# Second top-p step: first group's first sums on VectorE, second group's look within the walk's units, the walk's operand reloaded by quarters; first step: five chords instead of four

## The chip, the core and the metric

One core of a Trainium2 chip runs the whole program in one launch. Its engines run side by side and meet through semaphores: TensorE (PE, with its weight loads PEld), VectorE (DVE), ScalarE (ACT), GpSimd (POOL) and SyncE (SP), which here issues transfers. The metric is the device time of one execution in microseconds (us), lower is better; times quoted are medians of several executions.

## What is computed

Four graph layers follow one another on 2048 nodes with 512 features. The change lies in the second one, which makes two steps of a top-p attention beside a walk on a fixed adjacency:

```python
for s in range(STEPS):                      # STEPS = 2
    logits = (Xa @ W1) @ W2 @ (Xa @ W3).T
    # per row: keep the largest probabilities until their sum reaches P_TOP = 0.9,
    # softmax over what is kept
    A  = top_p_softmax(logits, P_TOP)
    Xf = R @ Xf                              # R = S / row sums of S
    Xa = A @ Xa
    Z  = Z + (Xf @ U1s[s] + Xa @ U2s[s])
```

## The kernel before

`top_attention` (L1374) runs once per step: the first call with `probes` = 4, `pull` = 0.4, `spare` = 5.0, the second with `last` = True and 3, 0.1, 8.0. The 2048 rows are 16 tiles of 128 rows, in four groups of four (`G` = 4). Two buffers `E[v]` hold a group's logits and then exponentials.

**A group.** PE computes the logits (L1647, L1649), ACT copies them out (L1761, L1763), DVE finds each row's eight largest (`heads`, L2068), ACT takes exponentials with their sums (`exps`, L1769 to L1773). Then DVE searches, row by row in all partitions at once, for the threshold above which the exponentials sum to 0.9 of the total (`search`). It keeps a bracket (`under`, `over`) of thresholds and sums. A `chord` (L1942 to L1951) places a new threshold between the two ends, and `narrow` sums what lies above it: four passes over 128x2048 on L1917, one per tile, and eight small operations. `probes` is the count of chords. `aim` (L1986 to L1993) sets a last threshold a little above the goal, and `single_out` goes through the group again: four passes on L2006, four maxima of eight on L2013, and some twenty small operations which pick the exact threshold if at most eight values lie between. `any_unresolved` (last operation L2053) reads back a flag over all rows of the group. If any row is unsettled, a second `single_out` runs for the group (from L2097, L2102 is its last preparation). At last L2121 masks the four tiles; each gives PE its signal `masked`.
PE then turns each masked tile (`turn_weights`, L1666, 16 transposes, copied by ACT on L1819) and multiplies (`values`, L1701).

**The second step's look.** So that DVE starts with a good guess, the second step has ACT look ahead: ACT takes a logarithm of the sums (L1778), POOL's `spreads` and `guess` (L1601 to L1617) and ACT work out a threshold (piece 0 on L1785, piece 1 on L1788 to L1793), and then ACT computes the sum above it for each tile by a Relu and a Sign pass (L1796, L1798; pieces 2 to 5), and puts it together (L1802, L1805; piece 6): `PIECES` = 7 pieces. DVE's `take_first` (from L1968) waits for that.

**The walk.** R @ Xf is done in units: one unit w multiplies one 128-row block of the adjacency (`edges`, 512 KB, two buffers) by a half of the features held in SBUF as three bf16 parts (`XW`, 3 MB, four quarters of four blocks): 48 matmuls on L1727 into one of four PSUM banks. 16 units are one pass. ACT copies the sum out (L1872), POOL adds the second term (L1581 or L1593) and stores it; in passes 0 and 1 (here called heavy units) ACT and POOL also split the result into three parts (L1879, L1588, L1862, L1568) and store them. The first step does pass 0, 16 units, all in group 0. The second does passes 1 to 3, 48 units, spread over its groups as `UNITS[1]` = (22, 9, 9, 8); they fill PE while DVE searches. Here w counts the units of one step. The first eight (`FIRST`) come before the second group's logits.

**Order.** All queues are written out by hand. SP issues for each unit its edges (waits for unit w-2 of PE) and then the second term `added` (waits for POOL's sum of unit w-2); the edges of unit w+1 stand behind that. At w = 16 and 32 it first waits for the whole pass and issues the four quarters of `XW`; `Xa` (4 MB) is issued after all 22 units of group 0. On ACT, group 0's look is spread over its first seven units; group 1's exponentials and all seven pieces stand behind unit 21 in one block, ahead of group 0's copies of turned weights; the looks for groups 2 and 3 are spread over the units of groups 1 and 2, one piece behind each, behind the exponentials.

## Time and profile before

| what | value |
|---|---|
| median of three runs | 3573.35 us (3569.66 to 3577.48) |
| profiled execution, its own time | 3569.51 us |
| its span, first to last instruction | 3567.8 us |
| mean granted clock of TensorE | 0.958 |
| busy share of the span: PE, DVE, ACT, POOL | 90%, 66%, 43%, 12% |
| first top-p step | about 970 to 1570 us of the span |
| second top-p step | about 1578 to 2180 us and its last products |

The page gives each engine's busy time; the time between is idle time before some instruction, and the trace names the engine or transfer that released it. In a timeline each line is an instruction or several alike in a row: start, duration, engine, source line, operation, tiles, count, and in square brackets the idle time just before and its releaser. "issue" means that the profile shows no releaser.

### The profile page before, as it was taken

The page shows a single profiled execution, that of the slowest core. Times are in us where ns is not written, and L with a number is a line of the kernel's source. Part 1 is how long each engine was busy: PE and PEld are TensorE (multiplying, and loading weights), DVE is VectorE, ACT ScalarE, POOL GpSimd, SP SyncE. Part 2 cuts the span into 40 slices and gives each one's busy share as a digit, 9 for nine tenths or more (in the row PEclk, how much of TensorE's full clock was granted, in tenths as well). Part 3 has the DMA queues.
Part 4 walks back from the last instruction along what each step waited for, and adds up shares of the span by engine and source line. Part 5 has one row for each costly group of instructions (what it writes and reads, how often), then busy time and mean ns, then how long its engine had stood idle before and what let it go on. Part 6 is the DMA issues. An engine that isn't in the chain of part 4 may idle for free. (4 is left out here: it accounts for less than half of the span.)

```text
span 3567.8 us, 71785 instructions
## 1 busy us (share of the span) xinstructions
PE 3201.3 (90%) x30598; PEld 2246.4 (63%) x30598; DVE 2338.5 (66%) x3516; ACT 1548.5 (43%) x2264; POOL 420.8 (12%) x613
## 2 busy tenths in 40 slices
PE   8799999979777999979499898779999799899999
PEld 5699999944355444437456655458998667444444
DVE  7788988735388887215889891869999733233332
ACT  4667777635443233135434511257777433111111
POOL 0200000012143000005203211310000000000000
PEclk9899999999998999989799999889999899999999
DMA  7541211143252000024412321821110321111110
GB/s 277 165 148 42 54 42 48 24 149 125 92 184 94 24 18 18 18 74 146 159 39 85 119 68 46 322 80 43 31 46 25 104 84 44 74 62 62 62 62 33
DMA packets 206364, 302.52 MB, mean 85 GB/s; under 512 B 116048, under 2 KB 133328, under 8 KB 198752
## 3 DMA queue, kind: packets, MB, share of 16 engines
q1 hardware_dynamic: 179296, 210.08, 18.4%
q0 software_dynamic: 26768, 88.10, 6.4%
q8 instruction: 229, 3.75, 0.4%
q14 instruction: 71, 0.58, 0.1%
HBM read 200.42 MB, written 96.67 MB: 83 GB/s over the span
## 5 line engine op out<-in xcount | busy, mean ns | idle before, releaser
L1701 PE MATMUL o<-Xa,WT 128*128 128x512 f32 x1024 | 446.8, 594 | 0.0
L538 ACT ACTIVATE M<-arow,fac 128x2048 bf16<-128x2048 f32 x192 | 372.2, 1995 | 142.6 <-PE room L716 142.3
L1018 PE MATMUL room<-R,above 128*128 128x195 bf16 x2048 | 402.4, 248 | 16.2 <-DVE under L941 13.3
L716 PE MATMUL room<-R,M 128*128 128x66 bf16 x12288 | 390.1, 193 | 9.5 <-issue 9.1
L716 PEld LDWEIGHTS room<-R,M 128*128 128x128 bf16 x12288 | 387.8, 97 | 10.5 <-issue 9.9
L1727 PE MATMUL zps<-XW,edges 128*128 128x256 bf16 x3072 | 344.6, 276 | 41.7 <-DMA edges<-tiles_dram 29.1
L1727 PEld LDWEIGHTS zps<-XW,edges 128*128 128x128 bf16 x3072 | 303.4, 99 | 85.7 <-issue 41.7
L1701 PEld LDWEIGHTS o<-Xa,WT 128*128 128x128 f32 x1024 | 193.8, 191 | 240.7 <-issue 240.7
L871 ACT ACTIVATE above<-arow,fac 128x1024 bf16<-128x1024 f32 x256 | 277.0, 1138 | 90.8 <-PE room L1018 89.4
L1917 DVE SCALAR_TENSOR_TENSOR below<-E,th 128x2048 bf16<-128x2048 f32 x128 | 308.8, 2467 | 1.1
L614 DVE TENSOR_TENSOR M<-M,adjT 128x2048 bf16<-128x2048 bf16 x192 | 227.6, 1219 | 69.7 <-ACT M L538 69.7
L1018 PE MATMUL room<-R,under 128*128 128x195 bf16 x1472 | 259.8, 249 | 0.0
L2824 PE MATMUL zps<-hT,qT 128*128 128x512 f32 x512 | 233.8, 601 | 8.0 <-DMA qT<-q_dram 5.6
L2844 PE MATMUL o<-V,eT 128*128 128x512 f32 x512 | 222.4, 592 | 0.0
L1018 PEld LDWEIGHTS room<-R,above 128*128 128x128 bf16 x2048 | 201.8, 99 | 28.0 <-issue 19.0
L699 PE MATMUL room_all<-R,adjT 128*128 128x99 bf16 x4096 | 195.3, 211 | 9.7 <-DVE R L608 8.0
L699 PEld LDWEIGHTS room_all<-R,adjT 128*128 128x128 bf16 x4096 | 192.9, 99 | 10.5 <-DVE R L608 8.6
L2068 DVE MAX8 head<-E 128x8 f32<-128x2048 f32 x32 | 72.7, 2289 | 173.5 <-ACT E L1761 151.9
L2902 DVE SCALAR_TENSOR_TENSOR z<-zps,row,a 128x2048 f32<-128x2048 f32 x16 | 37.6, 2351 | 226.5 <-PE zps L2824 226.5
L2844 PEld LDWEIGHTS o<-V,eT 128*128 128x128 f32 x512 | 96.0, 190 | 114.8 <-issue 114.8
L938 DVE TENSOR_TENSOR above<-above,adjT 128x2048 bf16<-128x2048 bf16 x128 | 156.2, 1220 | 17.1 <-ACT above L871 16.2
L2824 PEld LDWEIGHTS zps<-hT,qT 128*128 128x128 f32 x512 | 95.2, 193 | 111.8 <-issue 102.2
(417 smaller groups left out, 5299.1 us busy)
## 6 DMA issues: line engine op xcount, KB each, us to landing
edges<-tiles_dram SPq DMA_DIRECT2D x64, 512.0 KB, 3.8
arow<-arow_dram SPq DMA_DIRECT2D x24, 1024.0 KB, 5.1
raw<-in_adj SPq DMA_DIRECT2D x16, 1024.0 KB, 6.9
a<-in_adj SPq DMA_DIRECT2D x16, 1024.0 KB, 6.9
XW<-parts SPq DMA_DIRECT2D x16, 768.0 KB, 7.8
x<-in_x SPq DMA_DIRECT2D x32, 256.0 KB, 6.0
seq_dram<-seq POOLq DMA_DIRECT2D x32, 256.0 KB, 4.4
seq<-seq_dram SPq DMA_DIRECT2D x128, 64.0 KB, 4.1
```

The source lines that it names most:

```text
L538: nc.scalar.activation(M[(NT * h + j) % NM][:], arow[h % 2][:], ACT.Relu, bias=fac[:, 5, j, h:h + 1], scale=STEEP) \
L614: ins = nc.vector.tensor_tensor(M[(NT * h + j) % NM][:], M[(NT * h + j) % NM][:], adjT[:, j, :], ALU.min)
L699: ins = nc.tensor.matmul(acc_all[k][:, t % PER_ALL], adjT[:, j, cols(t, P)], R[:, slot, j, :, 1, :], start=(j == 0 and t % PER_ALL == 0), ...
L716: ins = nc.tensor.matmul(acc[k][:, t % PER].rearrange("p v w -> p (v w)"), M[(NT * h + j) % NM][:, cols(t, P)], R[:, slot, j, p].rearrange ...
L871: nc.scalar.activation(above[jp % NB][:, v, :], arow[h % 2][:, half * NH:(half + 1) * NH], ACT.Relu, bias=fac[:, 5, 2 * jp + v, h:h + 1], ...
L938: nc.vector.tensor_tensor(above[m][:], above[m][:], edge, ALU.min).then_inc(mask_done, 1)
L1018: ins = nc.tensor.matmul(acc[k][:, side].rearrange("p q w -> p (q w)"), mask, rows.rearrange("p q w -> p (q w)"), start=(j == 0 and n == 0 ...
L1701: ins = nc.tensor.matmul(o[:], WT[u % 2][:, j, :], Xa[:, j, :], start=(j == 0), stop=(j == NT - 1))
L1727: ins = nc.tensor.matmul(zps[:, b, 0:HALF_D], edges[b % 2][:, j, :], XW[:, j, p, :], start=(j + p == 0), stop=(j == NT - 1 and p == PARTS ...
L1917: ins = nc.vector.scalar_tensor_tensor(out=junk[u], in0=Ev[:, u, :], scalar=th[:, u:u + 1], in1=Ev[:, u, :], op0=ALU.is_ge, op1=ALU.mult, ...
L2824: ins = nc.tensor.matmul(zps[:, n * 512:(n + 1) * 512], qT[u][:, k, :], kT[:, k, n * 512:(n + 1) * 512], start=(k == 0), stop=(k == KC - 1))
L2844: ins = nc.tensor.matmul(o[:], eT[:, j, :], V[:, j, :], start=(j == 0), stop=(j == NT - 1))
```

## The change

- **First step**: `probes` is 5 instead of 4.
- **Second step, group 0**: ACT runs pieces 0 and 1 of the look ahead of unit 0 and nothing more of it; DVE computes the first sums itself, with one `sum_above` at the threshold that ACT and POOL worked out. ACT's units 0 to 7 carry no pieces. POOL's `spreads` and `guess` stand ahead of unit 0.
- **Second step, group 1**: exponentials and logarithm are moved on ACT from behind unit 21 to behind unit 14, and the seven pieces stand one behind each of units 15 to 21. POOL's `spreads` stands ahead of unit 15 and its `guess` behind it.
- **Walk's operand**: in the second step SP issues the edges of a pass's first unit, then the four quarters of `XW`, then that unit's `added`. The quarters 0 to 2 wait for `parts_used`, which PE raises in the last unit of a pass behind blocks 3, 7 and 11; quarter 3 waits for the end of the pass.
- `Xa` is issued behind the transfers of unit 7 instead of unit 21.

```diff
--- before.py
+++ after.py
@@ -1419,6 +1419,7 @@
         edges_loaded, added_loaded, onward_stored, split_stored = (
             [pr.sem(f"{n}{u}") for u in range(2)] for n in ("edges_loaded", "added_loaded", "onward_stored", "split_stored"))
         parts_loaded = [pr.sem(f"parts_loaded{q}") for q in range(4)]
+        parts_used = pr.sem("parts_used")
         walk_done, walk_read, walk_added, onward_done, high_done, rest_done, mid_done, low_done = (pr.sem(n) for n in (
             "walk_done", "walk_read", "walk_added", "onward_done", "high_done", "rest_done", "mid_done", "low_done"))
         parts_dram, base_dram, parts2_dram, onward_dram, edges_dram, walked_dram = walks
@@ -1477,10 +1478,8 @@
                         one(PASS0 + v, 4 * i + b, 4 * i + (b - NT * v), 2 * i + b // 2, b)
                 lo = end
 
-        def units_written_out(lo, hi, one, before=None):
+        def units_written_out(lo, hi, one):
             for w in range(lo, hi):
-                if before and w % NT == 0:
-                    before(PASS0 + w // NT)
                 one(PASS0 + w // NT, w, w % NT, w // 2, w % 4)
 
         FIRST, PIECES = (8 if last else 0), G + 3
@@ -1492,14 +1491,16 @@
                 sp.dma_start(Xa[:], xa_dram.rearrange("(t p) n -> p t n", p=P)).then_inc(x_loaded, 16)
 
             def load_parts(s):
-                if s > PASS0:
-                    sp.wait_ge(walk_done, NT * (s - PASS0) + 2)
                 if s == 3:
                     for u in range(2):
                         sp.wait_ge(split_stored[u], 16 * NT // 2)
                         sp.wait_ge(onward_stored[u], 16 * NT // 2)
                 src = (parts_dram if s < 2 else parts2_dram)[s % 2]
                 for q in range(4):
+                    if s > PASS0 and q < 3:
+                        sp.wait_ge(parts_used, 3 * (s - PASS0 - 1) + q + 1)
+                    elif s > PASS0:
+                        sp.wait_ge(walk_done, NT * (s - PASS0) + 2)
                     sp.dma_start(XW[:, cols(q, 4)].rearrange("p t q n -> p t (q n)"),
                                  src[cols(q, 4 * P), :].rearrange("(t p) n -> p t n", p=P)).then_inc(parts_loaded[q], 16)
 
@@ -1507,6 +1508,8 @@
                 u = b % 2
                 sp.wait_ge(walk_done, w + 1)
                 sp.dma_start(edges[u][:].rearrange("p j n -> p (j n)"), edges_dram[cols(t, P), :]).then_inc(edges_loaded[u], 16)
+                if last and t == 0:
+                    load_parts(s)
                 sp.wait_ge(walk_added, w + 1)
                 half = slice((s % 2) * HALF_D, (s % 2 + 1) * HALF_D)
                 sp.dma_start(added[u][:], (base_dram if s < 2 else onward_dram)[cols(t, P), half]).then_inc(added_loaded[u], 16)
@@ -1522,11 +1525,12 @@
                 load_xa()
             for g in range(NG):
                 if last:
-                    units_written_out(until(g - 1), until(g), load_unit, load_parts)
+                    units_written_out(until(g - 1), max(until(g - 1), FIRST), load_unit)
+                    if g == 0:
+                        load_xa()
+                    units_written_out(max(until(g - 1), FIRST), until(g), load_unit)
                 else:
                     units(sp, until(g - 1), until(g), load_unit)
-                if g == 0 and last:
-                    load_xa()
                 if g == 0 and not last:
                     sp.wait_ge(walk_done, NT + 2)
                     for s, u in zip((u0s, u1s), us):
@@ -1619,16 +1623,16 @@
             if last:
                 link_guess = Link(pool, order_guess)
             for g in range(NG):
+                look_at = (until(g - 1) if g else until(0) - PIECES) if last and g < NG - 1 else None
+                if last and g == 0:
+                    spreads(0, 0, link_guess)
+                    guess(0, 0, link_guess)
                 for w in range(until(g - 1), until(g)):
-                    at = w - until(g - 1)
-                    if last and at == 0 and g < NG - 1:
-                        spreads(g + (g > 0), (g + (g > 0)) % 2, link_guess)
+                    if w == look_at:
+                        spreads(g + 1, (g + 1) % 2, link_guess)
                     unit(PASS0 + w // NT, w, w % NT, w // 2, w % 4)
-                    if last and at == 0 and g < NG - 1:
-                        guess(g + (g > 0), (g + (g > 0)) % 2, link_guess)
-                if last and g == 0:
-                    spreads(1, 1, link_guess)
-                    guess(1, 1, link_guess)
+                    if w == look_at:
+                        guess(g + 1, (g + 1) % 2, link_guess)
                 for u in range(G):
                     result(G * g + u, G // 2 * g + u // 2, u % 2)
             for u in range(2):
@@ -1726,6 +1730,8 @@
                     for p in range(PARTS):
                         ins = nc.tensor.matmul(zps[:, b, 0:HALF_D], edges[b % 2][:, j, :], XW[:, j, p, :],
                                                start=(j + p == 0), stop=(j == NT - 1 and p == PARTS - 1))
+                    if last and t == NT - 1 and s < 3 and j in (3, 7, 11):
+                        ins.then_inc(parts_used, 1)
                 ins.then_inc(walk_done, 1)
 
             pe.sem_inc(walk_done, 2)
@@ -1894,20 +1900,23 @@
             if last:
                 link_ahead = Link(act, order_ahead)
                 log_of_sums(0, 0)
-                units_looking_ahead(0, FIRST, 0)
+                for piece in range(2):
+                    look_ahead(0, 0, link_ahead, piece)
+                act.sem_inc(ahead_done, G)
+                units_written_out(0, FIRST, unit)
             start_group(1)
             for g in range(NG):
                 if last and 0 < g < NG - 1:
                     exps(g + 1, (g + 1) % 2)
                     log_of_sums(g + 1, (g + 1) % 2)
                     units_looking_ahead(until(g - 1), until(g), g + 1)
-                else:
-                    units_written_out(max(until(g - 1), FIRST), until(g), unit)
-                if last and g == 0:
+                elif last and g == 0:
+                    units_written_out(FIRST, until(0) - PIECES, unit)
                     exps(1, 1)
                     log_of_sums(1, 1)
-                    for piece in range(PIECES):
-                        look_ahead(1, 1, link_ahead, piece)
+                    units_looking_ahead(until(0) - PIECES, until(0), 1)
+                else:
+                    units_written_out(until(g - 1), until(g), unit)
                 serve(g, g % 2)
 
         @block.vector
@@ -1963,8 +1972,7 @@
 
 
 
-            def take_first(g, link):
-                dve.wait_ge(ahead_done, G * (g + 1))
+            def take_first(link):
                 link.signals(nc.vector.tensor_tensor(side[:, 0, :], ahead[:, 1, :], goal[:], ALU.is_ge))
                 link.signals(nc.vector.tensor_tensor(side[:, 1, :], ahead[:, 1, :], goal[:], ALU.is_lt))
                 link.signals(nc.vector.tensor_tensor(share[:], ahead[:, 1, :], per_mean[:], ALU.mult))
@@ -2073,11 +2081,16 @@
 
             def search(g, v):
                 Ev, S, head_sum, head_root = E[v], sums[v], head_sums[v], head_roots[v]
-                link = Link(dve, order, g * BODY)
+                alone = 2 if last and g == 0 else 0
+                link = Link(dve, order, g * BODY + (2 if last and g else 0))
                 dve.wait_ge(exp_done, G * (g + 1))
                 open_bracket(link, S, head_sum, head_root)
                 if last:
-                    take_first(g, link)
+                    dve.wait_ge(ahead_done, G * (g + 1))
+                    if g == 0:
+                        link(nc.vector.tensor_tensor(th[:], ahead[:, 0, :], ahead[:, 0, :], ALU.mult))
+                        link(sum_above(Ev, ahead[:, 1, :]))
+                    take_first(link)
                     narrow(Ev, link)
                 pr.passed(dve)
                 with dve.Fori(0, probes) as k:
@@ -2127,7 +2140,7 @@
                 dve.wait_ge(inv_done, g + 1)
                 link.k += 1
                 dve.sem_inc(order, 1)
-                assert link.k == BODY, (link.k, BODY)
+                assert link.k == BODY + alone, (link.k, BODY)
 
             dve.wait_ge(steps_set, 1)
             heads(0, 0)
@@ -3003,7 +3016,7 @@
                          parts_dram, base_dram)
         walks = (parts_dram, base_dram, parts2_dram, onward_dram, tiles_dram, walked_dram)
         with nc.sbuf_tensor("keys1", [P, N], F32) as keys1, nc.sbuf_tensor("keys_low", [P, N], F32) as keys_low:
-            top_attention(pr, c, 4, 0.4, 5.0, False, h_dram, keys0, keys_low, None, z1, walks, keys_new=keys1, weights=w,
+            top_attention(pr, c, 5, 0.4, 5.0, False, h_dram, keys0, keys_low, None, z1, walks, keys_new=keys1, weights=w,
                           us=(ins["l1_U2_0"], ins["l1_U2_1"]), y_dram=y_dram)
             top_attention(pr, c, 3, 0.1, 8.0, True, y_dram, keys1, keys_low, z1, z2, walks, room=keys0)
         with nc.sbuf_tensor("adjT2", [P, NT, N], BF16) as adjT:

```

## Rows read from the trace of the kernel before

**Rows 1.** Timeline of PE, first step (start us, duration, engine, line [idle before <-releaser]).

```profile
1014.50 5.73 PE L1727 MATMUL zps<-XW,edges 128*128 128x256 bf16 x51 [1.55 <-ACT E L1763]
...
1122.20 3.73 PE L1666 MATMUL tw<-id,E 128*128 128x128 f32 x16 [20.32 <-issue]
...
1242.06 1.04 PE L1666 MATMUL tw<-id,E 128*128 128x128 f32 x8
...
1461.17 1.04 PE L1666 MATMUL tw<-id,E 128*128 128x128 f32 x8
```

**Rows 2.** Timeline of DVE, first step: search of group 0, first masks of groups 1, 3.

```profile
1042.57 0.84 DVE L1942 TENSOR_TENSOR share<-goal,under 128x4 f32<-128x4 f32 x1 [0.39 <-DVE over L1962]
...
1059.59 0.16 DVE L1986 TENSOR_TENSOR hit<-under 128x4 f32<-128x4 f32 x1 [0.21 <-DVE over L1962]
...
1091.67 0.14 DVE L2053 TENSOR_REDUCE flagi<-flag 1x1 int32<-1x4 f32 x1
...
1118.14 0.14 DVE L2053 TENSOR_REDUCE flagi<-flag 1x1 int32<-1x4 f32 x1
...
1219.77 2.35 DVE L2121 SCALAR_TENSOR_TENSOR E<-E,thr 128x2048 f32<-128x2048 f32 x1 [1.56 <-issue]
...
1442.18 2.35 DVE L2121 SCALAR_TENSOR_TENSOR E<-E,thr 128x2048 f32<-128x2048 f32 x1 [1.33 <-issue]
```

**Rows 3.** Timeline of PE, second step.

```profile
1715.95 4.43 PE L1727 MATMUL zps<-XW,edges 128*128 128x256 bf16 x20 [13.90 <-DMA edges<-tiles_dram]
...
1771.45 1.94 PE L1666 MATMUL tw<-id,E 128*128 128x128 f32 x8 [21.47 <-issue]
...
1787.67 2.65 PE L1701 MATMUL o<-Xa,WT 128*128 128x512 f32 x4
...
1860.58 9.66 PE L1727 MATMUL zps<-XW,edges 128*128 128x256 bf16 x87
...
1915.87 1.09 PE L1666 MATMUL tw<-id,E 128*128 128x128 f32 x8 [0.57 <-ACT walked L1872]
...
2007.93 2.29 PE L1727 MATMUL zps<-XW,edges 128*128 128x256 bf16 x10 [12.20 <-DMA edges<-tiles_dram]
...
2051.37 1.04 PE L1666 MATMUL tw<-id,E 128*128 128x128 f32 x8
...
2115.81 4.42 PE L1727 MATMUL zps<-XW,edges 128*128 128x256 bf16 x39
...
2157.73 1.04 PE L1666 MATMUL tw<-id,E 128*128 128x128 f32 x8
```

**Rows 4.** Timelines of ACT and DVE, opening of the second step.

```profile
1606.10 0.46 ACT L1872 ACTIVATE walked<-zps,inv_deg 128x256 f32<-128x256 f32 x1
...
1615.32 0.19 ACT L1793 ACTIVATE minus_th<-th_ahead 128x4 f32<-128x4 f32 x1
...
1645.18 0.16 DVE L1968 TENSOR_TENSOR side<-ahead,goal 128x4 f32<-128x4 f32 x1 [39.56 <-ACT ahead L1805]
```

**Rows 5.** Timeline of DVE, second step: first masks of groups 0 and 3.

```profile
1768.98 2.35 DVE L2121 SCALAR_TENSOR_TENSOR E<-E,thr 128x2048 f32<-128x2048 f32 x1 [1.41 <-DVE flagi L2053]
...
2144.34 2.35 DVE L2121 SCALAR_TENSOR_TENSOR E<-E,thr 128x2048 f32<-128x2048 f32 x1 [1.07 <-DVE flagi L2053]
```

**Rows 6.** Timeline of POOL, first step, beside the search of group 0.

```profile
1031.03 2.42 POOL L1581 TENSOR_TENSOR onward<-walked,added 128x256 f32<-128x256 f32 x1 [0.97 <-ACT walked L1872]
...
1038.76 2.77 POOL L1581 TENSOR_TENSOR onward<-walked,added 128x256 f32<-128x256 f32 x1
```

**Rows 7.** Timeline of ACT, second step: unit 14's last copy, end of the look in group 1.

```profile
1703.19 0.41 ACT L1879 CAST split<-onward 128x256 bf16<-128x256 f32 x1 [2.33 <-POOL onward L1581]
...
1906.11 1.22 ACT L1805 ACTIVATE ahead<-signs,with_all,half_th 128x1 f32<-128x1 f32 x4
```

**Rows 8.** DMA issues, 1570 to 2160 us: KB each, median us to landing.

```profile
edges<-tiles_dram SPq DMA_DIRECT2D x48, 512.0 KB, 3.7
XW<-parts SPq DMA_DIRECT2D x12, 768.0 KB, 8.0
```

## The prediction

> **What bounds the kernel now.** I read the page first (TensorE, from here PE, is busy nearly throughout, so only stretches in which it stands still can give time back), then the list of waits between 950 and 2180 us, then the timelines of PE, VectorE (DVE), ScalarE (ACT) and GpSimd (POOL) there. PE stands still in four places.
> - First step, group 0: the walk ends at 1122.20 - 20.32 = 1101.9 and PE waits for the first masked tile of DVE's search [rows 1]. In that search stand two decisions on L2053, 26.5 us apart (1091.67, 1118.14): the first found a row unsettled, and a whole second `single_out` ran [rows 2].
> - Second step, group 0: the walk ends at 1771.45 - 21.47 = 1750.0, the first transposes at 1771.45 wait for DVE, and the product follows only at 1787.67, because ACT was still in the look for group 1 [rows 3].
> - The two reloads of the walk's operand: 13.90 us before unit 16 (1715.95), 12.20 before unit 32 (2007.93) [rows 3].
> - DVE itself had its bracket ready and waited 39.56 us for ACT's look, to 1645.18 [rows 4].
>
> **First step: a fifth chord.** It adds four passes and fourteen small operations per group. The last chord of group 0, under the walk, went from 1042.57 to 1059.59: 17.0 us [rows 2]; one without the walk is four passes of 2.35 and about 2.3 us of small ones, 11.7. The fifth lies under the walk too: 15 to 17, I take 15.5. If the bracket then is narrow enough, the 26.5 us of the repair go: 11.0 us to the good. PE has nothing else from 1101.9 on, so after this PE waits for DVE still, 20.3 - 11 = 9.3 us, and all of the 11 counts. (Bounds: 9.5 to 14.8, with a chord of 17 and of 11.7.)
> In groups 1 to 3 the chord costs 11.7 of DVE and PE has cover: group 1's first mask is there at 1219.77 + 2.35 = 1222.1, and its transposes start at 1242.06; group 3's at 1444.5 against 1461.17 [rows 1, 2]. The maxima of the next group (L2068) follow 11.7 later and come to ACT about when it begins the exponentials; I allow 1 to 2 us of delay per group. It adds up along the search of group 3: 16.6 of cover against 11.7 + 2. Cost 0; without the cover it would be 11.7 a group.
>
> **Second step, group 0's first sums on DVE.** ACT still computes the threshold (pieces 0 and 1, with POOL's `spreads` and `guess`), but ahead of unit 0. Today these lie between 1606.10 and 1615.51, with two units' copies among them (some 2 us); alone they end between 1611 and 1615.5, I take 1613 [rows 4]. DVE then makes its four sums, 9.4 us quiet and 11 beside POOL: 1624, where today it is let go at 1645.18: 21 us earlier. The rest of the search is as long as before: the first mask comes at 1771.3 - 21 = 1750 to 1752 [rows 5].
> The price is on ACT's queue. Unit 0's copy out of PSUM (L1872) waits until 1613 instead of 1606.10, 7 us, and behind it POOL's sum, behind that `added` and then the edges of unit 3 on SP's queue. PE has four banks and two operand buffers, so some of the 7 is absorbed: 0 to 7, I take 4. Sixteen passes of ACT (2.0 us each, two a tile) leave the eight units of the first look, which frees ACT sooner, but POOL now works beside DVE.
> What that does: a sum of POOL beside DVE's passes took 2.42 and 2.77 us, and two units' sums stood 7.7 us apart (1031.03, 1038.76) [rows 6]. Against it, the 16 units of the first step ran in 1101.9 - 1014.50 = 87.4 us beside such a search, 5.46 each [rows 1], while a quiet unit takes (2157.73 - 2115.81) / 8 = 5.24 [rows 3]. So 0.2 us a unit: 2 us over eight, and I take 6 us in all by which unit 8 starts later. The Trainium skill (SBUF — State Buffer, section "SBUF: two separate sides") says that DVE instructions with two SBUF inputs and POOL's share a port pair as an exclusive lock, the loser waiting for the whole instruction. The 2.77 us sum agrees with that; a rule so strict speaks against putting the search beside more units, and is the mechanism of rival C.
> `Xa` (4 MB) moves from behind unit 21 to behind unit 7 on SP's queue, ahead of the edges of unit 8. At the rate of the reload (3.5 MB in 13.9 us [rows 3]) it needs 16 us; two units (10.5) and the second group's sixteen logits products lie between its issue and unit 8. Cost 0 to 4, in the 6 above.
>
> **Second step, group 1's look within the units.** Today unit 15 starts at 1715.95 - 13.90 - 5.24 = 1696.8; ACT is done with unit 14 at 1703.6, 6.8 later [rows 7]. After the change unit 15 starts at 1702.8, and ACT begins the exponentials at 1709.6. How long exponentials, seven pieces and the units between take is shown by group 1, which has this order already: PE's products end at 1860.58 and the look ends at 1907.3, 46.7 us, of which 0.8 precede the exponentials [rows 3, 7]: 45.9. Unit 15 is one of the heavy kind (4 us more): ACT is free at 1759.5. From the first copy of weights to the first product I take the 2.4 us of today: product at about 1762. The other two are ready before: DVE's mask at 1750 to 1752, PE's walk at 1703 + 50 = 1753. So ACT ends last, and the gain is 1787.7 - 1762 = 26 us. Bounds: if ACT were free in time, DVE's mask and four transposes give 1756, a gain of 32; below, rival C. What was DVE's wait for ACT at group 1 becomes nothing or a few us, and all later groups follow PE.
>
> **The operand by quarters.** Today 3 MB and then the edges are issued when unit 15 ends. Now the edges go first, and quarter q follows when PE has used it: at 1.3, 2.6, 3.9 and 5.2 us into unit 15. Four queued quarters land 8.0 us after issue in the median, 512 KB of edges alone 3.7 [rows 8]; so a quarter alone is between, I take 4.7 (3.7 and another 256 KB at the reload's rate). The last lands 10 to 13 us into unit 15, 5 to 8 after its end, and PE computes on the first three meanwhile: unit 16 is done about 8 after unit 15, where today 13.90 and a unit of 5.24, at least 19, pass. PE alone would gain 11 a reload. At unit 16 that is already in the 26, where ACT is the bound. At unit 32, the nine units of group 2 take 5.2 + 2051.37 - 1995.7 = 60.9 us, and the nine of group 1, with the same look and no reload, 1915.3 - 1860.58 = 54.7 [rows 3]. ACT's pace leaves a gain of 6 (3 to 11). Group 3's mask is there at 2146.7, PE comes at 2157.73 [rows 3, 5]: 11 us of cover, so the 6 stays. SP waits on `parts_used` inside unit 16 and 32, and behind that stand `added` and the edges of the next unit; both were behind the whole reload already.
>
> **The sum.** 11 + 26 + 6 = 43 us. The profiled execution took 3569.51 (span 3567.8): 3526.5. The median of the runs is 3.84 above it, so I forecast 3530. Groups 1 and 2 of the second step and everything behind 2180 us are shifted, not changed.
>
> **Rivals.**
> B. The fifth chord doesn't settle group 0: the repair stays and the chord is added, +15.5 instead of -11. The sum is -16.5: 3557. For it: all four groups of the second step repair, after five sums each, so a count of passes is no proof. Against: with four chords three of four groups of this very step need no repair, and here a chord is added to the same rule.
> C. DVE and POOL get in each other's way over the eight opening units: at 7.7 us a unit instead of 5.24, 20 us of the 26 go: -23, 3550. For it: the spacing of 7.7 us was measured beside such a search [rows 6]; against: the average of 5.46 in the first step [rows 1]. The lock that the Trainium skill describes (SBUF — State Buffer, same section) would be its reason.
> D. ACT keeps up: 32 at group 0, 11 at unit 32, 13 in the first step: -56, 3517. For it: the reload stall and the exponentials now overlap. Against: group 1 shows ACT as the pace.
> E. Slower than before: a fifth chord that throws the aim off, so that groups 1 to 3 of the first step repair too. Each then has 11.7 + 25 = 36.7 us more of search against a cover of 16.6 to 20: 17 to 20 exposed. With B's 3557, one more group gives about 3575, and from there it is slower; all three give 3612. Nothing in the rows shows such an effect.
>
> **How the numbers follow.** Forecast 0.66 (its own range 3518 to 3543: 26 +-7, 6 +5/-3, 11 +4/-2), B 0.12, C 0.09, D 0.08, E 0.03, and 0.02 for anything else. The range 3512 to 3558 takes in B to D. About 0.2% (7 us) is what a measurement of this kernel tells from no change. Faster by more: 0.92; within it, for combinations of B and C: 0.04; slower: 0.04.
>
> **What would show it.** One decision on L2053 in group 0 of the first step, PE's wait before its first transposes about 9 us instead of 20.3. DVE's first sum of the second step at about 1613 less 11, its wait for ACT a few us. First product about 37 us earlier than 1787.67, with ACT's copy as releaser, not DVE. Stalls at units 16 and 32 of some 1 to 3 us per quarter instead of 13.9 and 12.2. Wrong would be: a second L2053 decision in the first step; PE waiting at unit 3 to 8 for edges by over 10 us; DVE as the releaser of the first transposes by a large wait; no gain in group 2 beyond that of group 0.

## The result and the profile after

The changed kernel takes 3530.42 us in the median of three runs (3526.09 to 3531.47), against 3573.35 before; the ratio of the runs is 0.9876, 95% interval [0.9854, 0.9899]. Run again beside the experiments it gave 0.9884 [0.9867, 0.9900]. The forecast was 3530 (3512 to 3558). Its profiled execution took 3531.47, the longest of its three, and the one before 3569.51, a little below the shortest of its three; so the spans of the two traces differ by 38.1 us only (3567.8 and 3529.7), where the medians differ by 42.9. From the page after, the span and the busy times:

```profile
span 3529.7 us, 71861 instructions
PE 3207.8 (91%) x30598; PEld 2245.3 (64%) x30598; DVE 2378.6 (67%) x3566; ACT 1532.0 (43%) x2240; POOL 455.2 (13%) x613
```

PE has the same number of matmuls; POOL has the same 613 instructions and is busy 34 us longer (420.8 before). So the same work of POOL takes longer, for which a reason has to be found in the timelines.

In the changed kernel `flagi` is on L2061 (L2053 before), the mask on L2134 (L2121), `take_first` from L1976 (L1968), `aim` from L1994 (L1986), the transposes on L1670 (L1666), the product on L1705 (L1701), the walk on L1731 (L1727), POOL's first sum on L1585 (L1581).

**First step** (answers [rows 1, 2]), timelines of PE and DVE after:

```profile
1017.06 3.11 PE L1731 MATMUL zps<-XW,edges 128*128 128x256 bf16 x27 [1.51 <-ACT E L1769]
...
1116.31 3.60 PE L1670 MATMUL tw<-id,E 128*128 128x128 f32 x16 [10.51 <-issue]
...
1454.77 1.06 PE L1670 MATMUL tw<-id,E 128*128 128x128 f32 x8
```

```profile
1079.40 0.16 DVE L1994 TENSOR_TENSOR hit<-under 128x4 f32<-128x4 f32 x1 [0.21 <-DVE over L1971]
...
1111.60 0.14 DVE L2061 TENSOR_REDUCE flagi<-flag 1x1 int32<-1x4 f32 x1
...
1113.62 2.58 DVE L2134 SCALAR_TENSOR_TENSOR E<-E,thr 128x2048 f32<-128x2048 f32 x1 [1.88 <-issue]
...
1451.41 3.26 DVE L2134 SCALAR_TENSOR_TENSOR E<-E,thr 128x2048 f32<-128x2048 f32 x1 [1.32 <-issue]
```

One decision at 1111.60 instead of two, and PE's wait fell from 20.32 to 10.51 us. From the first logits of this step (974.32 before, 976.72 after) to the start of the second step's walk (1597.92, 1592.02) it is 623.6 before and 615.3 after: 8.3 us gained. The last line matters too: group 3's first mask ends at 1454.67, and its transposes start at 1454.77.

**Second step** (answers [rows 3 to 6]), PE, then DVE, then ACT, then POOL:

```profile
1592.02 8.17 PE L1731 MATMUL zps<-XW,edges 128*128 128x256 bf16 x49 [4.27 <-issue]
...
1654.13 1.19 PE L1653 MATMUL zps<-keys,qs 64*128 64x512 f32 x1 [10.92 <-issue]
...
1666.45 3.78 PE L1731 MATMUL zps<-XW,edges 128*128 128x256 bf16 x33 [1.30 <-ACT E L1767]
...
1711.81 1.47 PE L1731 MATMUL zps<-XW,edges 128*128 128x256 bf16 x12 [3.26 <-DMA XW<-parts]
...
1736.73 3.56 PE L1731 MATMUL zps<-XW,edges 128*128 128x256 bf16 x19 [3.79 <-issue]
...
1754.85 1.09 PE L1670 MATMUL tw<-id,E 128*128 128x128 f32 x8 [0.57 <-ACT walked L1878]
...
1758.29 1.88 PE L1705 MATMUL o<-Xa,WT 128*128 128x512 f32 x4
...
1885.12 1.09 PE L1670 MATMUL tw<-id,E 128*128 128x128 f32 x8 [0.57 <-ACT walked L1878]
...
1970.33 5.67 PE L1731 MATMUL zps<-XW,edges 128*128 128x256 bf16 x36 [2.82 <-DMA XW<-parts]
...
2013.33 1.04 PE L1670 MATMUL tw<-id,E 128*128 128x128 f32 x8
...
2119.70 0.49 PE L1670 MATMUL tw<-id,E 128*128 128x128 f32 x3
```

```profile
1604.86 0.16 DVE L2091 TENSOR_TENSOR th<-ahead 128x4 f32<-128x4 f32 x1 [5.12 <-ACTq L1905]
...
1615.59 0.51 DVE L1976 TENSOR_TENSOR side<-ahead,goal 128x4 f32<-128x4 f32 x1
...
1739.25 2.35 DVE L2134 SCALAR_TENSOR_TENSOR E<-E,thr 128x2048 f32<-128x2048 f32 x1 [1.42 <-DVE flagi L2061]
...
2112.17 2.35 DVE L2134 SCALAR_TENSOR_TENSOR E<-E,thr 128x2048 f32<-128x2048 f32 x1 [1.06 <-DVE flagi L2061]
```

```profile
1604.89 0.47 ACT L1878 ACTIVATE walked<-zps,inv_deg 128x256 f32<-128x256 f32 x1 [0.18 <-ACT minus_th L1799]
...
1653.31 0.41 ACT L1885 CAST split<-onward 128x256 bf16<-128x256 f32 x1 [3.74 <-DMA parts<-split]
...
1708.04 0.30 ACT L1775 ACTIVATE head_e<-head,nmx 128x8 f32<-128x8 f32 x1
...
1756.69 1.05 ACT L1825 COPY WT<-tw 128x512 f32<-128x512 f32 x2
```

```profile
1605.45 2.54 POOL L1585 TENSOR_TENSOR onward<-walked,added 128x256 f32<-128x256 f32 x1 [1.75 <-ACT walked L1878]
...
1649.07 0.73 POOL L1585 TENSOR_TENSOR onward<-walked,added 128x256 f32<-128x256 f32 x1
```

Counted from the walk's start, the first product comes after 166.3 us instead of 189.8 (23.5 gained). From there to group 1's transposes it is 126.8 instead of 128.2 (1.4), on to group 2's 128.2 instead of 135.5 (7.3), on to group 3's 106.4 both times. So 8.3 + 23.5 + 1.4 + 7.3 = 40.5; the execution profiled after was 2.4 us later where the first step begins, which makes the 38.1. Behind group 3's transposes both traces have 1410 us left.

PE stands still in new places: 10.92 us before the second group's logits (5.73 before), a few us at units 17 to 20. Unit 8 starts 74.4 us after unit 0 (62.0 before, 1659.95 - 1597.92). The reload costs 3.26 us and some 2.7 more for the other quarters, instead of 13.90.

### The profile page after: what moved, and what is told of

The parts are those of the page before. It is cut to its first block and busy times, and to the rows that moved or that the text cites. A ratio compares the mean times of both kernels' runs of the same rounds, so it can differ in the third digit from the quotient of the medians.

```text
span 3529.7 us, 71861 instructions
## 1 busy us (share of the span) xinstructions
PE 3207.8 (91%) x30598; PEld 2245.3 (64%) x30598; DVE 2378.6 (67%) x3566; ACT 1532.0 (43%) x2240; POOL 455.2 (13%) x613
## 5 line engine op out<-in xcount | busy, mean ns | idle before, releaser
L1705 PE MATMUL o<-Xa,WT 128*128 128x512 f32 x1024 | 445.3, 593 | 0.0
L1018 PE MATMUL room<-R,above 128*128 128x195 bf16 x2048 | 403.7, 249 | 16.2 <-DVE under L941 13.3
L1731 PE MATMUL zps<-XW,edges 128*128 128x256 bf16 x3072 | 349.8, 277 | 35.2 <-issue 19.5
L1731 PEld LDWEIGHTS zps<-XW,edges 128*128 128x128 bf16 x3072 | 303.9, 99 | 83.8 <-issue 31.4
L1926 DVE SCALAR_TENSOR_TENSOR below<-E,th 128x2048 bf16<-128x2048 f32 x148 | 354.8, 2452 | 1.3
L1705 PEld LDWEIGHTS o<-Xa,WT 128*128 128x128 f32 x1024 | 193.0, 190 | 239.9 <-issue 239.9
```

What stands on the lines that cost most here:

```text
L1018: ins = nc.tensor.matmul(acc[k][:, side].rearrange("p q w -> p (q w)"), mask, rows.rearrange("p q w -> p (q w)"), start=(j == 0 and n == 0 ...
L1705: ins = nc.tensor.matmul(o[:], WT[u % 2][:, j, :], Xa[:, j, :], start=(j == 0), stop=(j == NT - 1))
L1731: ins = nc.tensor.matmul(zps[:, b, 0:HALF_D], edges[b % 2][:, j, :], XW[:, j, p, :], start=(j + p == 0), stop=(j == NT - 1 and p == PARTS ...
L1926: ins = nc.vector.scalar_tensor_tensor(out=junk[u], in0=Ev[:, u, :], scalar=th[:, u:u + 1], in1=Ev[:, u, :], op0=ALU.is_ge, op1=ALU.mult, ...
```

## The experiments

All times below are counted from the start of unit 0 of the second step (for `e9` see there), in us; the ratio is that to the kernel before, measured on the same chip.

| kernel | unit 8 | PE's wait for logits | DVE's first mask | first product | group 3's transposes | ratio [95%] |
|---|---|---|---|---|---|---|
| before | 62.0 | 5.7 | 171.1 | 189.8 | 559.8 | |
| changed | 74.4 | 10.9 | 147.2 | 166.3 | 527.7 | 0.9876 [0.9854, 0.9899] |
| changed again | 74.4 | 12.3 | 146.8 | 166.1 | 526.8 | 0.9884 [0.9867, 0.9900] |
| e1 four chords | 73.8 | 12.2 | 146.2 | 167.5 | 527.6 | 0.9917 [0.9900, 0.9933] |
| e2 whole reload | 74.4 | 12.2 | 147.1 | 166.0 | 534.5 | 0.9901 [0.9885, 0.9918] |
| e3 first sums on ACT | 70.7 | 9.9 | 164.0 | 169.7 | 528.1 | 0.9884 [0.9868, 0.9901] |
| e4 Xa behind unit 21 | 71.0 | 7.1 | 147.3 | 170.1 | 532.9 | 0.9895 [0.9879, 0.9912] |
| e5 look 1 after the units | 74.5 | 12.1 | 148.0 | 193.8 | 555.8 | 0.9958 [0.9941, 0.9975] |
| e6 look 0 as before | 63.9 | 8.3 | 172.3 | 178.2 | 536.7 | 0.9918 [0.9901, 0.9934] |
| e7 Xa by eighths | 72.2 | 10.6 | 148.5 | 169.1 | 529.4 | 0.9897 [0.9880, 0.9913] |
| e8 threshold behind units | 70.9 | 13.3 | 148.4 | 169.5 | 529.6 | 0.9876 [0.9860, 0.9893] |
| e10 logits before splitting | 68.2 | 5.0 | 147.8 | 160.8 | 521.1 | 0.9871 [0.9854, 0.9887] |
| e12 and look a unit earlier | 68.4 | 6.4 | 146.2 | 162.5 | 521.9 | 0.9853 [0.9837, 0.9869] |

**The reference.** The changed kernel again.

> The changed kernel itself, on the chip of the other runs of this series, as their reference. Theory: its ratio to the kernel before is 0.988 again, with the first step 8 us and the second 32 us shorter than before. Rival: chip and run decide some of the 43 us, and the ratio moves by over 0.002.

3527.50 us against 3570.49, ratio 0.9884; first step 614.5, second 526.8. The ratio moved by 0.0008, and the stages by under 1 us: the first reading stands.

**e1, the chord alone undone.**

```diff
-            top_attention(pr, c, 5, 0.4, 5.0, False, ...
+            top_attention(pr, c, 4, 0.4, 5.0, False, ...
```

> The changed kernel with four chords in the first step instead of five, all else as changed. Theory: the fifth chord settles group 0 and so takes its second single_out away. Then the second decision returns in group 0 of the first step, PE waits about 19 us for the first masked tile instead of 10.5, and the time is 8 to 9 us above the changed kernel's, some 34 us below the kernel before. Rival: the repair went for another reason (or the gain of the first step is not the chord's); then one decision stays and the time is within 2 us of the changed kernel.

Timelines of DVE and PE of this kernel:

```profile
1088.62 0.14 DVE L2061 TENSOR_REDUCE flagi<-flag 1x1 int32<-1x4 f32 x1
...
1115.13 0.14 DVE L2061 TENSOR_REDUCE flagi<-flag 1x1 int32<-1x4 f32 x1
```

```profile
1119.19 1.08 PE L1670 MATMUL tw<-id,E 128*128 128x128 f32 x4 [20.29 <-issue]
```

The second decision is back, PE waits 20.29 us again, and the first step is 623.6 us long, as before the change, 8.3 above the changed kernel. The second step is untouched (527.6). In the medians the distance is larger, 3540.44 against 3527.50, taken on two chips; what lies beyond the 8.3 us is in no stage that I compared and stays unexplained. The theory holds.

**e5, group 1's look behind the units again.**

```diff
-                    units_written_out(FIRST, until(0) - PIECES, unit)
+                    units_written_out(FIRST, until(0), unit)
                     exps(1, 1)
                     log_of_sums(1, 1)
-                    units_looking_ahead(until(0) - PIECES, until(0), 1)
+                    for piece in range(PIECES):
+                        look_ahead(1, 1, link_ahead, piece)
```
(and POOL's `spreads` and `guess` behind unit 21 with it)

> The changed kernel with group 1's exponentials and all seven pieces of its look in one block behind unit 21 again, as before. Theory: that block (35 us on ACT in the kernel before) stands ahead of the copies of turned weights, so it sets the first product whatever DVE does: about 28 us above the changed kernel. Rival: DVE's late start was what counted, and this block was mostly hidden behind it: 5 to 12 us above.

PE and ACT of this kernel:

```profile
1742.65 1.09 PE L1673 MATMUL tw<-id,E 128*128 128x128 f32 x8 [0.56 <-ACT walked L1881]
...
1779.73 1.06 PE L1708 MATMUL o<-Xa,WT 128*128 128x512 f32 x1
```

```profile
1776.23 1.22 ACT L1814 ACTIVATE ahead<-signs,with_all,half_th 128x1 f32<-128x1 f32 x4
...
1777.35 1.04 ACT L1828 COPY WT<-tw 128x512 f32<-128x512 f32 x2
```

PE has turned weights in PSUM at 1743, and the product comes at 1779.73, behind ACT's last piece: 193.8 instead of 166.3, 28.1 us over the whole step, as forecast. The first product is even later than before the change (189.8), though DVE's mask comes 23 us earlier: an earlier mask is worth nothing while this block stands. Of all that was undone by itself, this costs most.

**e6, group 0's look as before**, its seven pieces behind units 0 to 6, with POOL's guess beside unit 0.

```diff
-                for piece in range(2):
-                    look_ahead(0, 0, link_ahead, piece)
-                act.sem_inc(ahead_done, G)
-                units_written_out(0, FIRST, unit)
+                units_looking_ahead(0, FIRST, 0)
```

> The changed kernel with group 0's look as before: its seven pieces on ACT, one behind each of units 0 to 6, DVE waiting for it; group 1's look within the units, the reload by quarters and five chords as changed. Theory: DVE is let go 47 us after the walk's start as before, masks its first tile at 173 and the first product follows 4 us later, at 177 instead of 166 us after the walk's start; unit 8 starts up to 6 us earlier than in the changed kernel, which helps nobody: 7 to 11 us above the changed kernel. Rival: what the first sums on DVE give is handed back by the later start of unit 8 and by DVE's cover in the later groups, as it was when only the sums went back to ACT; then within 3 us of the changed kernel.

PE of this kernel:

```profile
1767.19 3.09 PE L1671 MATMUL tw<-id,E 128*128 128x128 f32 x13 [11.03 <-issue]
```

PE waits 11.03 us for DVE's first mask; first product at 178.2, whole step 9.9 us longer (536.7 against 526.8). The theory holds for the product and the time. Unit 8 starts at 63.9, 10.5 us earlier, where up to 6 were expected: with neither ACT's block ahead of unit 0 nor DVE beside POOL, `Xa`'s early load alone makes 1.9 of the 12.4 us.

**e3, only the sums back on ACT**: the threshold is still worked out ahead of unit 0, but ACT sums one tile behind each of units 0 to 3.

```diff
-                act.sem_inc(ahead_done, G)
-                units_written_out(0, FIRST, unit)
+                for w in range(FIRST):
+                    unit(PASS0 + w // NT, w, w % NT, w // 2, w % 4)
+                    if w + 2 < PIECES:
+                        look_ahead(0, 0, link_ahead, w + 2)
...
-                    if g == 0:
-                        link(nc.vector.tensor_tensor(th[:], ahead[:, 0, :], ahead[:, 0, :], ALU.mult))
-                        link(sum_above(Ev, ahead[:, 1, :]))
```

> The changed kernel, but ACT makes group 0's first sums again (one tile behind each of units 0 to 3, put together behind unit 4), with the threshold still worked out ahead of unit 0. So ACT's block ahead of unit 0 stays and DVE is quiet during the opening units. In the changed kernel unit 8 starts 12.5 us later than before, measured from the start of the step. Theory: most of that is POOL, whose sums run at 2.5 us in the median beside DVE's passes instead of 0.72. Then POOL's sums are 0.72 to 0.75 us here, unit 8 starts 6 us or more earlier than in the changed kernel, but DVE is let go some 15 us later and becomes the last of three at the first product: in all 5 to 10 us above the changed kernel. Rival: the delay is ACT's block of some 6 us ahead of unit 0 and the transfers behind it; then unit 8 starts within 3 us of the changed kernel's.

POOL's first sum of a unit during the opening (minimum/median/maximum ns of those that the trace has), here and in the changed kernel run again:

```profile
L1585 POOL TENSOR_TENSOR onward<-walked,added x7: 726/728/737, 1605.5 to 1637.9; 128x256 f32<-128x256 f32 x7
```

```profile
L1585 POOL TENSOR_TENSOR onward<-walked,added x7: 724/2546/2768, 1600.9 to 1637.6; 128x256 f32<-128x256 f32 x7
```

With DVE quiet, the same sum takes 0.73 us, beside its passes 2.55 in the median. At its longest, 2.77 us, it has 2.04 us of waiting in it, less than one pass of 2.35. That fits the exclusive lock that the Trainium skill describes (SBUF — State Buffer, section "SBUF: two separate sides"): of the two engines the one that starts first has the shared port pair for its whole instruction. But unit 8 starts at 70.7, only 3.7 us earlier: the theory that most of the 12.4 us is POOL fell. With e6 the whole can be split in this order: 1.9 for `Xa`, 70.7 - 63.9 = 6.8 for ACT's block ahead of unit 0, 3.7 for DVE beside POOL. The shares depend on the order: taken out of the changed kernel alone, `Xa` is worth 3.4 (e4) and the block 3.5 (e8).
The forecast of the time, 5 to 10 us above, fell too. The whole step is 528.1, within 0.4 to 1.3 us of the changed kernel's, and the ratio is the same 0.9884.

```profile
1758.67 3.46 PE L1670 MATMUL tw<-id,E 128*128 128x128 f32 x16 [9.35 <-issue]
```

DVE has its mask 17 us later and PE waits 9.35 us for it, the first product comes 3.4 us later, and most of this is made good up to group 3. Of the 9.9 us which the new look of group 0 is worth, the move of the threshold ahead of unit 0 brings 8.6, and the sums on DVE, the change's first item, about 1.

**e2, the reload as a whole.**

```diff
-                    if s > PASS0 and q < 3:
-                        sp.wait_ge(parts_used, 3 * (s - PASS0 - 1) + q + 1)
-                    elif s > PASS0:
+                    if s > PASS0 and q == 0:
                         sp.wait_ge(walk_done, NT * (s - PASS0) + 2)
```
(and the edges behind the quarters)

> The changed kernel with the walk's operand reloaded as before (after the whole pass, ahead of the edges). Theory: the reload lies on PE's path at both places: a stall of 12 to 14 us returns before units 16 and 32, group 2's walk gets 7 us longer, and group 0's, where PE and ACT ended within 3 us of each other, 8 us: 13 to 16 us above the changed kernel. Rival: ACT's queue is what ends last in group 0 and hides the reload there: 5 to 8 us above.

PE of this kernel:

```profile
1714.74 5.50 PE L1728 MATMUL zps<-XW,edges 128*128 128x256 bf16 x37 [12.62 <-DMA edges<-tiles_dram]
...
1970.43 9.80 PE L1728 MATMUL zps<-XW,edges 128*128 128x256 bf16 x75 [12.36 <-DMA edges<-tiles_dram]
```

Both stalls are back, but the first product comes at 166.0, no later than in the changed kernel; all of the 6.9 us of the step come at unit 32. The rival holds: in group 0 the stall lies beside ACT's exponentials, and PE, once through it, runs into no other. In the changed kernel PE comes past the reload sooner and then waits 1.55 and 3.79 us for what stands behind ACT.

**e4, Xa behind unit 21 again**, and **e7, Xa in eight parts** behind units 7 to 14.

```diff
-                    units_written_out(until(g - 1), max(until(g - 1), FIRST), load_unit)
-                    if g == 0:
-                        load_xa()
-                    units_written_out(max(until(g - 1), FIRST), until(g), load_unit)
+                    units_written_out(until(g - 1), until(g), load_unit)       # e4
+                    if g == 0:
+                        load_xa()
```

```diff
+                    for w in range(until(g - 1), until(g)):                    # e7
+                        load_unit(PASS0 + w // NT, w, w % NT, w // 2, w % 4)
+                        if 7 <= w < 15:
+                            load_eighth(w - 7)
```

> The changed kernel with Xa's load back behind the transfers of unit 21. Theory: Xa's early burst costs little before unit 8 (1 to 3 us of its start), while a load issued at the end of the walk needs some 16 us and would land 5 us or so behind the moment at which PE has its first turned weights: 2 to 6 us above the changed kernel. Rival: the early burst is what delays unit 8; then unit 8 starts 5 us or more earlier, and the time is the changed kernel's or lower.

> The changed kernel with the 4 MB of Xa cut into eight transfers of 512 KB, one behind the transfers of each of units 7 to 14. In the changed kernel PE waits 10.9 us for the second group's logits after unit 7 and ACT's last copies there wait 3.7 and 3.9 us for stores of split parts, while Xa's 4 MB are under way. Theory: Xa's burst delays these stores and through them ACT; then PE's wait falls to some 6 us, unit 8 starts 4 to 6 us earlier, and the whole is 3 to 5 us faster than the changed kernel. Rival: the wait is POOL's backlog from running beside DVE; then it stays within 2 us of 10.9 and the time is the changed kernel's.

PE of e4:

```profile
1749.49 0.77 PE L1669 MATMUL tw<-id,E 128*128 128x128 f32 x5 [0.56 <-ACT walked L1877]
...
1756.82 3.78 PE L1704 MATMUL o<-Xa,WT 128*128 128x512 f32 x4 [3.27 <-DMA Xa<-y_dram]
```

e4: unit 8 is 3.4 us earlier and the first product, which now waits 3.27 us for `Xa`, 4.0 later; the step is 532.9, 5 to 6 us longer, as the theory had it. The move of `Xa` was needed once the product comes early. e7: PE's wait stayed at 10.6, unit 8 starts only 2.2 us earlier, and the step is 2 us longer, so the forecast of 3 to 5 us faster fell. Half of its theory is true all the same. These are ACT's waits from unit 0 to unit 8, in the changed kernel and in e7 (total us, times, longest):

```profile
ACT split L1868 <- POOL rest L1592: 22.0, 7, 4.6
ACT split L1885 <- DMA parts<-split: 9.7, 4, 3.9
ACT split L1885 <- POOL onward L1585: 7.6, 4, 2.7
```

```profile
ACT split L1872 <- POOL rest L1596: 23.9, 7, 4.6
ACT split L1889 <- POOL onward L1589: 9.9, 5, 2.7
ACT split L1889 <- DMA parts<-split: 4.2, 3, 2.1
```

`Xa`'s burst does hold ACT up through the stores, 9.7 us of waits against 4.2 in e7 (and 2.4 in e4), but of the 5.5 us that e7 takes away POOL takes 4.2 back.

**e8, the threshold behind units 0 and 1 again**, the sums still on DVE.

```diff
+                for w in range(FIRST):
+                    unit(PASS0 + w // NT, w, w % NT, w // 2, w % 4)
+                    if w < 2:
+                        look_ahead(0, 0, link_ahead, w)
+                    if w == 1:
+                        act.sem_inc(ahead_done, G)
```
(and POOL's `spreads` ahead of unit 0 and `guess` behind it)

> The changed kernel with the threshold of group 0 worked out behind units 0 and 1 again (as before), the first sums still on DVE. Theory: ACT's block ahead of unit 0 is some 6 us of the 12.5 us by which unit 8 starts later, but only where POOL is not the pace; since POOL's backlog beside DVE is the pace, unit 8 starts 1 to 4 us earlier, DVE is let go 2 to 4 us later, for which it has the slack, and the time is within 3 us of the changed kernel. Rival: the block is the pace: unit 8 starts 6 us earlier and the first product with it.

Unit 8 at 70.9, 3.5 us earlier, as the theory had it, though the block's price was 6.8 in the comparison of e3 with e6. That beside DVE's passes POOL takes back the other half fits the waits above, but no run shows it by itself. First product 3 us later, step 2 to 3 longer, ratio 0.9876: no change that the times can tell. Why the first product moves the wrong way was not followed up.

**e9, the second group's logits ahead of the whole walk.**

```diff
-        FIRST, PIECES = (8 if last else 0), G + 3
+        FIRST, PIECES, XA_BEHIND = 0, G + 3, 8
...
             start_group(0)
-            exps(0, 0)
             act.sem_inc(walk_read, 4)
+            if last:
+                start_group(1)
+            exps(0, 0)
```

> The changed kernel with the second group's logits ahead of the whole walk, and on ACT ahead of group 0's exponentials (Xa still behind unit 7). Theory: PE's wait of 10.9 us between units 7 and 8 goes, ACT's and DVE's start of group 0 comes 9 to 10 us later, and DVE, which had its first mask 15 us ahead of PE in the changed kernel, has the slack for it: first product at about 160 instead of 166 us after the start of the walk, counted with the logits before it, and 4 to 9 us faster than the changed kernel. Rival: the later start of DVE's search makes DVE the last at the first product, and the time stays within 2 us or gets longer.

```profile
1753.36 2.35 DVE L2136 SCALAR_TENSOR_TENSOR E<-E,thr 128x2048 f32<-128x2048 f32 x1 [1.41 <-DVE flagi L2063]
```

```profile
1755.82 3.64 PE L1670 MATMUL tw<-id,E 128*128 128x128 f32 x16 [7.69 <-issue]
```

3528.49 us, ratio 0.9885 [0.9869, 0.9902]. Counted from DVE's first maximum of the step, which is ahead of both orders, the first product comes after 180.7 us (177.2 in the changed kernel run again) and group 3's transposes after 539.3 (538.0). DVE's first mask was complete at 1755.7, PE's transposes started at 1755.8, while the walk had ended at 1748.1: DVE is the last again. The rival holds.

**e10, logits before splitting.** ACT picks the second group's queries ahead of unit 7 and copies its logits out right behind unit 7's copy; the splitting of units 6 and 7, which waits for POOL, comes behind.

```diff
-                units_written_out(0, FIRST, unit)
-            start_group(1)
+                units_written_out(0, FIRST - 1, unit)
+                for u in range(G):
+                    pick_queries(G + u, u)
+                w = FIRST - 1
+                read_unit(PASS0, w, w, w // 2, w % 4)
+                for u in range(G):
+                    keep_logits(G + u, u)
+                split_unit(PASS0, w, w // 2)
+            else:
+                start_group(1)
```

> The changed kernel, but on ACT the second group's queries are picked ahead of unit 7, and its logits are copied out right behind unit 7's copy out of PSUM, before unit 6's and 7's results are split (which waits for POOL). Theory: PE's wait of 10.9 us between units 7 and 8 is ACT standing behind POOL's backlog; it falls to about 4 us, unit 8 starts 6 to 7 us earlier, and since PE and ACT end last in group 0, the first product comes 3 to 7 us earlier: 3 to 7 us faster than the changed kernel. Rival: POOL's backlog comes back at units 8 to 14 and holds ACT's exponentials of group 1 where they are; then unit 8 starts earlier and the first product does not, and the time stays within 2 us.

```profile
1647.37 1.22 PE L1653 MATMUL zps<-keys,qs 64*128 64x512 f32 x1 [4.95 <-ACT walked L1882]
```

PE's wait is 4.95 us and its releaser is now ACT's copy of unit 7. Unit 8 starts 6.2 us earlier, the first product 5.3, and the step is 5.7 us shorter than when the changed kernel was run again. The theory holds in the trace. The medians say 3523.61 against 3527.50, ratios 0.9871 and 0.9884, whose intervals overlap.

**e12, e10 with group 1's look one unit earlier**, on ACT and POOL.

```diff
-                    units_written_out(FIRST, until(0) - PIECES, unit)
+                    units_written_out(FIRST, until(0) - PIECES - 1, unit)
...
-                    units_looking_ahead(until(0) - PIECES, until(0), 1)
+                    units_looking_ahead(until(0) - PIECES - 1, until(0), 1)
```

> The kernel with the logits ahead of the splitting (e10), and group 1's exponentials and pieces one unit earlier (behind unit 13, pieces behind units 14 to 20). Theory: in group 0 ACT's queue is what ends last, and PE's stalls behind the exponentials come from it; DVE has its first mask some 9 us before PE turns it. Then the stalls move forward by a unit and the last unit has no piece behind it: first product 2 to 5 us earlier than in e10, and 2 to 5 us faster than e10. Rival: the exponentials now keep ACT from the split parts of one more heavy unit just when the operand is reloaded, or DVE's mask is next: no more than 1 us faster than e10, or slower.

First product 162.5, step 521.9: no better than e10, the rival. The median is 3521.06, ratio 0.9853 [0.9837, 0.9869], the lowest of all; its trace shows no stage in which it would beat e10, so I count e10 and e12 as one result. In the medians e10 is 3.9 and e12 6.4 us below the changed kernel run again, on other chips; the intervals of the ratios still touch it, so what shows the gain is the 5.7 us of e10's step.

## Why the prediction was right, and where not

- **The first step.** Forecast -11, measured -8.3. The mechanism is shown by e1. The mis-sized term is the fifth chord: from the search's first operation to the first of `aim` it was 58.0 us with four and 75.3 with five, so 17.3 instead of the 15.5 taken, just beyond the 17 of the stated bounds. The last chord beside the walk had been 17.0 [rows 2], and I took less than the nearest row. Another 0.8 went behind the chords, most of it between the last decision and the first transposes, 4.71 us instead of 4.06; the first mask took 2.58 instead of 2.35.
- **"16.6 of cover against 11.7 + 2" in group 3.** The cost of 0 was right, and barely: the cover was used up to 0.1 us (1454.67 to 1454.77). The search was 12.7 us longer, began 2.9 later against PE, and its first mask took 3.26 instead of 2.35 us. One more chord would be exposed in full there.
- **Group 0 of the second step.** Forecast -26, measured -23.5. That ACT's queue and not DVE's mask ends last was right, and e5 shows that its block is the main thing. The step that missed is the price of the opening: unit 8 starts 12.4 us later where I took 6. I let four banks absorb nearly half of ACT's block (4 of 7). The block delays unit 0's copy by less than I took, 4.7 us (12.9 after unit 0's start instead of 8.2), and yet costs 6.8 at unit 8 by e3 and e6: nothing was absorbed, and where the other 2 come from no run shows. The POOL term, taken as 2 from the average pace of the first step, was 3.7, and `Xa`, which I had put into the same 6, was 1.9. That only some 2 us of the error remain in the product is luck, an error the other way: from unit 8 to the product I had 96 us, and it took 91.8. Of the 4.2, 2.1 lie before ACT's exponentials (at 1708.04, 41.6 after unit 8), 1.3 in the exponentials and pieces, and 0.9 between ACT's first copy of weights and the product.
- **DVE's mask** was forecast 21 us earlier and came 23.8 earlier. The last 17 us of this were nearly irrelevant: e3 has the mask 17 us later and loses about 1 us, while e6, which has it another 8 later, loses 9.9 in all. The prediction had DVE ready 10 to 12 us ahead of ACT, and yet gave one price of 26 us to both items of group 0 and didn't say how little of it hangs on the sums.
- **The reload.** Forecast 6 at unit 32 and nothing of its own at unit 16: 7.3 and, by e2, 0. This is the part which came nearest.
- **Group 1** gave 1.4 us that I had not forecast; 0.8 of it is the first product's matmuls, which ran at a lower clock before the change (last section).
- Of the rivals, B (repair stays) and E (more repairs) did not happen: each group of the first step has one decision. C named a real mechanism, at 3.7 us instead of 20. D's first step, group 0 and reload did not reach the sizes that it needed.

The forecast of 43 us and the measured 42.9 of the medians agree more closely than the parts do, and that closeness is luck: in the traces it is 40.5 us, from 8.3, 23.5, 1.4 and 7.3 instead of 11, 26, 0 and 6, and the three executions of the kernel before alone lie 8 us apart.

## What to carry to other kernels

When several engines are about to end together, list for each the time at which it would be ready, before pricing a change that makes one of them early: here a move of sums that gave DVE its mask 17 us sooner was worth about 1 us, and taking a 35 us block out of ACT's queue ahead of a copy that PE waits for was worth 28. Work moved ahead of the first of a row of pipelined units has to be counted in full if every unit behind it is paced by the same chain (ACT, POOL, the transfer for the next unit): here it cost 6.8 us with DVE quiet and 3.5 beside DVE's passes, and the free banks hid nothing of it in the first case. And an instruction that waits for a slow engine should not stand ahead of the copies which PE needs next: e10's reordering cut a wait of 10.9 to 5.0 us by nothing else.

## What the runs showed of the hardware

A POOL sum over 128x256 f32 takes 0.73 us with DVE quiet (e3) and 2.55 in the median, up to 2.77 (changed kernel run again), while DVE makes `scalar_tensor_tensor` passes with two SBUF inputs. The eight opening units then stand (1649.07 - 1605.45) / 7 = 6.2 us apart on POOL, more than the 5.24 us of PE. DVE pays as well: its passes of 2.35 us took 2.75 in the median and up to 2.81 during the opening, and the fifth chord cost 17.3 us beside the walk in group 0, and 11.7 in group 1, where PE and ACT multiply and copy but POOL has little to do.

The granted clock of TensorE is a second reason why long stalls are dear, which the prediction left out. Each line has a stretch, its length, PE's busy time and matmuls, the granted clock, and the transfers; first before the change, behind stalls of 13.90, 21.47 and 12.20 us, then in the changed kernel, behind 3.26, 0.57 and 2.82 us:

```profile
1715.95:1720.35 4.40, 4.40 (x21) 0.50 0.34 129
1771.45:1773.39 1.94, 1.94 (x8) 0.50 0.00 0
2007.93:2010.20 2.27, 2.27 (x11) 0.50 0.69 262
```

```profile
1711.81:1713.28 1.47, 1.47 (x12) 1.00 1.05 401
1754.85:1755.94 1.09, 1.09 (x8) 1.00 0.00 0
1970.33:1976.00 5.67, 5.54 (x36) 0.77 0.77 274
```

Behind the long stalls PE worked at 0.50, the lower level (1.2 GHz), and eight transposes took 1.94 us; behind the first two of the changed kernel it had 1.00 (2.4 GHz), and eight transposes took 1.09; behind the third it had 0.77 on average, so a short stall isn't always free of this. Group 0's first 32 products took 14.67 us before and 13.90 after. So a part of what the change gave, 0.8 us in that last case, is the clock and not the wait itself; over the whole execution the mean went from 0.958 to 0.964.
